# Attention probabilities divided by their sums on GpSimd before they are transposed, instead of the weighted values after

## The chip, the cores and the metric

The kernel runs on the 8 cores of one Trainium2 chip, one batch element on each core, with no exchange between cores. The time is device microseconds of the slowest core. PE is TensorE, DVE is VectorE, ACT is ScalarE, POOL is GpSimd, and SP is SyncE, which issues most DMAs.

## The reference

For each of 8 sequences of 512 rows of 512 numbers: a layer norm, 16 heads of 64 queries with one key and one value head shared by all, a null key and value ahead of the others, a relative bias from a small net, a causal softmax, and an output product with a second layer norm and the residual. Cut to what matters:

```python
xn = ln(x, g_norm)
q = (xn @ Wq).reshape(b, n, HEADS, DIM_HEAD).transpose(0, 2, 1, 3)
k, v = split(xn @ Wkv);  k, v = concat([null], k), concat([null], v)
q = l2norm(q) * q_scale;  k = l2norm(k) * k_scale
sim = einsum('bhid,bjd->bhij', q, k) * SCALE + attn_bias      # 16 x 512 x 513
sim = where(causal, -max, sim)
attn = softmax(sim, axis=-1)
out = einsum('bhij,bjd->bhid', attn, v)
return x + ln(out.transpose(0, 2, 1, 3).reshape(b, n, 1024) @ Wout, g_out)
```

## The kernel before

Every engine has its own queue, and one written list, `SCHEDULE`, sets the order of all of them: each engine walks through it and issues the entries that are its own (`name:number`, with `@scalar`, `@vector` or `@gpsimd` where an entry can go to several). Semaphores alone tie the engines together, so an instruction that waits holds up all that stands behind it in its engine's queue.

The heads are worked in 8 pairs. Of a pair p and its head h (0 or 1):

- `scores` (PE): eight tiles a pair, four per head, of 128 query rows by 512, 384, 256 and 128 keys (the causal part; the largest first), two half-precision matmuls each, into one of three banks `ps_s`.
- `add_bias` (DVE): adds the bias from `tb`, takes the row's extreme, writes the tile into a slot of `pr`. There are `HEADSLOTS` = 4 slots, one per head.
- `null_distance` (POOL), `null_exponent` (ACT): the null key's exponent. `exponent` (ACT): the tile's exponents in place, with their row sums into `rs`. `denominator` (POOL): row sum plus null exponent. `invert` (DVE): the reciprocal `rr`.
- `turn` (PE): the exponents are transposed in five groups a pair (`GROUP`), four tiles of 128 x 128 each, into two banks `ps_pt` in turn; `drain` (ACT or DVE) copies a group into one of four buffers `pts`.
- `pv` (PE): the values are weighed with the transposed exponents in three sets, both heads into the one bank `ps_o`.
- The division comes last. `spread` (POOL) copies the reciprocals over 64 columns a head into `rrw`, a sixth `turn` (`turn_sums`) transposes these four tiles, a sixth `drain` (`drain_sums`, ACT) copies them into `rb`, and `scale_out` (DVE) multiplies `ps_o` by `rb` into `of`. `hi_out` (ACT) rounds `of` to the matmul's high part, `lo_out` (POOL for six pairs, DVE for two) takes the rest. The second half of `spread` places the null probabilities in `pnat`.
- `out` (PE): 32 output products, (row tile, pair), three matmuls each (high x high, high x low, low x high).

The next pair's first `pv` waits until `scale_out` has read `ps_o`. In the same list, ahead of and beside the first pairs: the last projections of the queries (`project_q`, `turn_q`, `square_q`, `sum_q`, `root_q`, `scale_q`, `hi_q`, `lo_q`), and `null_values`, which multiplies the null value with the output weights. `null_key_weights` (POOL) and `null_weights` (DVE) earlier form products of the query weights with the null key, in four buffers `prod` laid over `of`, `rb`, `rrw` and `pr`.

The lines that the profile names most: 777 and 778 `scores`, 787 `turn`, 797 the transposed sums, 812 `pv`, 827 `out`, 756 `null_values`, 1051 `exponent`, 1064 and 1561 `drain` on ACT and DVE, 1071 the drain of the sums, 1078 `hi_out`, 488 `lo_out`, 1188 powers of -1/2, 1233 `null_scores`, 1248 `denominator`, 1255 `spread`, 1546 `add_bias`, 1554 `invert`, 1569 `scale_out`, 1217 `null_key_weights`.

Of the kernel before, what the change touches and what calls it, by code (L numbers as in the profile page):

```python
# [28 lines left out]
HEADSLOTS = 4  # L29
GROUPS = 5  # L30
TURNS = GROUPS + 1
# [52 lines left out]
    exponent:1 exponent:2 exponent:3 lo_q:5@gpsimd sum_q:6 null_distance:1 scores:3 lo_q:6@gpsimd null_scores:4 scores:4 scores:5
    add_bias:0 add_bias:1 add_bias:2 null_scores:5 null_scores:6 null_values:0 add_bias:3 first_null_values:0 scale_q:6 add_bias:4
    add_bias:5 add_bias:6 add_bias:7 turn:0 scores:6 scores:7 turn_q:4 project_q:7 null_exponent:0 exponent:4 exponent:5 hi_q:6
    exponent:6 drain_q:4 null_exponent:1 exponent:7 square_q:7 drain:0@vector drain:1@scalar add_bias:8 invert:0 sum_q:7 add_bias:9
    add_bias:10 invert:1 scale_q:7 add_bias:11 add_bias:12 denominator:0 denominator:1 turn:1 scores:8 turn_q:5 turn:2 turn:3
    scores:9 scores:10 pv:0 turn:4 scores:11 scores:12 scores:13 drain:2@scalar drain:3@scalar drain:4@vector root_q:7
    null_distance:2 spread:0 spread:1 exponent:8 exponent:9 exponent:10 drain_q:5 hi_wo:2 exponent:11 exponent:12 hi_q:7  # L90
    null_distance:3 lo_q:7@gpsimd denominator:2 denominator:3 null_distance:4 null_scores:7 add_bias:13 add_bias:14 add_bias:15
    add_bias:16 add_bias:17 scale_out:0 pv:1 scores:14 scores:15 turn:5 pv:2 scores:16 scores:17 drain:5 drain:6@vector add_bias:18
# [1646 lines left out]
```

## Time and profile before

| | us |
|---|---|
| median of the runs shown | 168.91 (168.75 to 169.07, 2 runs) |
| the profiled execution, own time | 170.29 |
| its span on core 3, the slowest | 168.5 |
| spans of the other cores | 164.7 to 167.2 |
| PE busy | 156.2 (93%) |
| DVE, ACT, POOL busy | 116.1, 106.6, 80.0 |

The profile is of one execution, on the core that took longest; times in it count from the first instruction of that core. Matmul ends are modelled, and matmuls are pipelined, so that a matmul's duration is longer than the distance to the next one's start. The chain of waits gives each piece only the time by which it moved the end.

### The profile page before, as it was taken

To read this page: it belongs to the slowest core of one execution; us is meant where nothing else is said; L and a number is where in the kernel's file an instruction comes from. 1 tells how busy PE (TensorE), PEld (TensorE's weight loads), DVE (VectorE), ACT (ScalarE), POOL (GpSimd) and SP (SyncE) were. 2 spreads that over 40 slices of the span, in tenths; PEclk is the share of its full clock that TensorE was granted. 3 is DMA by queue.
4 is the path that set the end of the run, shared out by engine and by line. 5 is a ranking of instruction groups with operands and counts; after the bars stand their busy time and mean duration, and the time that the engine had idled before them with its cause. 6 is when DMAs were issued, how large, how long until landed. Compare 5 with 4: busy or idle time off the path is not lost.

```text
span 168.5 us, 3218 instructions; the slowest of 8 cores (164.7 to 168.5 us)
## 1 busy us (share of the span) xinstructions
PE 156.2 (93%) x965; PEld 112.6 (67%) x965; DVE 116.1 (69%) x322; ACT 106.6 (63%) x260; POOL 80.0 (47%) x154
## 2 busy tenths in 40 slices
PE   1799999998999999699999999999999999999970
PEld 1789778886689876187466556576666847588850
DVE  3583899999996686834789689978277671310794
ACT  0681876337550678887999989876989948710000
POOL 6055503999959757624533389131135433030311
PEclk9999999889999999879999999999999999999996
DMA  3899915300005301017045221816080000000033
GB/s 69 189 272 223 286 36 170 145 0 0 6 6 132 121 4 31 2 30 250 0 125 159 51 106 40 246 27 191 4 215 3 0 8 2 0 4 0 0 117 132
DMA packets 8771, 14.32 MB, mean 85 GB/s; under 512 B 1307, under 2 KB 2160, under 8 KB 8754
## 3 DMA queue, kind: packets, MB, share of 16 engines
q1 hardware_dynamic: 8710, 14.11, 29.4%
q8 instruction: 8, 0.13, 0.4%
q14 instruction: 9, 0.07, 0.2%
q10 hardware_dynamic: 44, 0.01, 0.1%
HBM read 12.11 MB, written 1.09 MB: 78 GB/s over the span
## 4 chain that ended last, share of the span: by engine, by line
PE 69%; DVE 16%; issue 6%; POOL 2%; DMA 2%; ACT 1%; DVEq 1%; ACTq 0%; POOLq 0%
PE ps_o L812 10%; PE ps_pt L787 10%; PE ps_g L827 7%; PE ps_s L777 5%; PE ps_s L827 5%; PE ps_s L653 4%; PE ps_s L778 4%; PE ps_s L731 3%; PE ps_g L731 3%; PE ps_o L731 3%; PE ps_g L700 3%; PE ps_pt L797 2%; DMA vec<-L_cond_g 2%; DVE xt_lo L1452 2%; PE ps_g L756 2%
## 5 line engine op out<-in xcount | busy, mean ns | idle before, releaser
L1546 DVE CUSTOM_DVE_ANT_0 pr<-ps_s,tb,nsn 128x512 f32<-128x512 f32 (+1 forms) x64 | 33.5, 547 | 14.5 <-PE ps_s L778 13.5
L1051 ACT ACTIVATE pr<-pr,mn 128x512 f32<-128x512 f32 (+1 forms) x64 | 35.1, 551 | 0.3
L787 PE MATMUL ps_pt<-ident,pr 128*128 128x128 f32 x160 | 23.2, 278 | 0.1
L787 PEld LDWEIGHTS ps_pt<-ident,pr 128*128 128x128 f32 x160 | 18.4, 142 | 7.1 <-ACT pr L1051 3.1
L812 PE MATMUL ps_o<-pts,v 128*64 128x512 f32 (+3 forms) x128 | 21.6, 448 | 0.2 <-DVE pts L1561 0.2
L777 PE MATMUL ps_s<-ka,qa 128*128 128x512 f16 (+1 forms) x64 | 18.7, 306 | 1.4 <-DVE mn L1546 1.3
L778 PE MATMUL ps_s<-kb,qb 65*128 65x512 f16 (+1 forms) x64 | 18.7, 304 | 0.0
L1188 POOL TENSOR_TENSOR rq<-qssg,half 128x8 f32<-128x8 f32 x8 | 14.1, 1772 | 5.8 <-DVE qssg L1480 5.6
L1064 ACT ACTIVATE pts<-ps_pt 128x512 f32<-128x512 f32 x24 | 13.8, 590 | 4.3 <-PE ps_pt L787 3.9
L777 PEld LDWEIGHTS ps_s<-ka,qa 128*128 128x128 f16 x64 | 6.3, 99 | 10.9 <-DVE mn L1546 5.3
L1241 POOL TENSOR_TENSOR dn<-nsn,mn 128x4 f32<-128x4 f32 x16 | 3.1, 198 | 21.8 <-DVE mn L1546 21.8
L812 PEld LDWEIGHTS ps_o<-pts,v 128*64 128x64 f32 x128 | 7.3, 135 | 8.4 <-issue 8.0
L1561 DVE COPY pts<-ps_pt 128x512 f32<-128x512 f32 x16 | 10.9, 686 | 2.8 <-PE ps_pt L787 2.1
L653 PE MATMUL ps_s<-ident,avg 128*128 128x128 f32 x48 | 11.2, 392 | 1.7 <-POOL avg L1162 1.7
L1051 ACT ACTIVATION_READ_ACCUMULATOR pr<-pr,mn 128x1 f32 x64 | 12.1, 189 | 0.0
L653 PEld LDWEIGHTS ps_s<-ident,avg 128*128 128x128 f32 x48 | 9.4, 283 | 2.0 <-POOL avg L1162 1.7
L1255 POOL COPY rrw<-rr 128x256 f32<-128x256 f32 x16 | 6.3, 396 | 7.2 <-DVE rr L1554 7.0
L476 POOL TENSOR_TENSOR qn<-qf,qn 128x512 f16<-128x512 f32 x6 | 7.0, 1164 | 2.6 <-ACT qn L1014 2.6
L1014 ACT ACTIVATE qn<-qf 128x512 f16<-128x512 f32 x8 | 5.0, 627 | 5.0 <-PE ps_pt L746 2.9
L778 PEld LDWEIGHTS ps_s<-kb,qb 65*128 65x128 f16 x64 | 6.4, 100 | 1.6
L488 POOL TENSOR_TENSOR xt_lo<-of,xt_hi 128x512 fp32r<-128x512 f32 x3 | 3.8, 1280 | 7.5 <-ACT xt_hi L1078 7.5
L471 POOL TENSOR_TENSOR wq_lo<-qa,wq_hi 128x512 fp32r<-128x512 f32 x3 | 3.9, 1292 | 7.1 <-DVE wq_lo L471 6.9
(272 smaller groups left out, 401.5 us busy)
## 6 DMA issues: line engine op xcount, KB each, us to landing
tb<-bias_rows SPq DMA_DIRECT2D x8, 512.0 KB, 4.2
xs<-x SPq DMA_DIRECT2D x8, 256.0 KB, 4.2
qa<-L_cond_Wq SPq DMA_DIRECT2D x4, 512.0 KB, 12.4
xs<-L_cond_Wout SPq DMA_DIRECT2D x4, 512.0 KB, 4.6
pr<-L_cond_w SPq DMA_DIRECT2D x2, 512.0 KB, 7.8
qb<-qa SPq DMA_DIRECT2D x7, 128.0 KB, 2.3
out<-xs SPq DMA_DIRECT2D x3, 256.0 KB, 2.1
wkv_in<-L_cond_Wkv SPq DMA_DIRECT2D x1, 256.0 KB, 13.7
```

Of the source, the lines that this page charges most:

```text
L653: pe.matmul(net_banks[0][:, 0:P], avg[:], ident[:], start=True, stop=True)
L731: mm = pe.matmul(bank[:], xt[:, k, r], w[:, k, cols], start=k == 0 and xt is xt_hi and w is wq_hi, stop=k == KC - 1 and xt is xt_lo)
L777: pe.matmul(o, qa[:, 2 * p + h, r], ka[:, N - S_N[t]:], start=True, stop=False)
L778: pe.matmul(o, qb[p % 2][:, h, r], kb[0:DH + 1, N - S_N[t]:], start=False, stop=True).then_inc(qk_ps, 1)
L787: mm = pe.transpose(ps_pt[n % 2][:, col + (t - b) * P:col + (t - b + 1) * P], pr[:, slot(p, h), S_AT[t] + (t - b) * P:S_AT[t] + (t - b + 1 ...
L812: mm = pe.matmul(ps_o[h * DH:(h + 1) * DH, b * P:N], v[:, b, :], pts[:, (GROUPS * p + g) % PSLOTS, col:col + (T - b) * P], start=b == 0, s ...
L827: pe.matmul(end_banks[t][:], o(q)[:, r], w[:, q, :], start=q == 0 and w is wo_hi and o is ot_hi, stop=False)
L1051: act.activation(e, e, ACT.Exp, bias=mn[:, s, t:t + 1], scale=-1.0, accum_out=rs[:, s, t:t + 1]).then_inc(exp_done, 1)
L1064: act.activation(pts[:, n % PSLOTS, :], ps_pt[m % 2][:], ACT.Copy).then_inc(pt_drained[m % 2], 1)
L1188: pool.tensor_tensor(dst, src, half[0:dst.shape[0], 0:width], ALU.pow).then_inc(ready, 1)
L1546: dve.tensor_tensor_reduce(pr[:, s, S_AT[t]:S_AT[t] + S_N[t]], ps_s[i % SBANKS][:, 0:S_N[t]], tb[p % 2][:, h, 0:S_N[t]], 1.0, nsn[:, t, 2 ...
L1561: dve.tensor_copy(pts[:, n % PSLOTS, :], ps_pt[m % 2][:]).then_inc(pt_drained[m % 2], 1)
```

## The change

The exponents are divided by their sum where they lie, in `pr`, by a new POOL instruction per tile (`scale`, 64 in all), and only then transposed. So a transpose group waits for `scaled` instead of `exp_done`. The transposed sums, their drain and `scale_out` are gone, and `spread` keeps only its second half as `place_null`. `hi_out` reads `ps_o`, and `lo_out`, now on DVE for all pairs, takes the rest from `ps_o` too; the next pair's first `pv` waits for `lo_out` (`o_ready`). There are six slots instead of four. `null_key_weights` uses four smaller buffers in turn, all in `pr`. The written order of all engines from the first pairs on is a new one; 24 drains of groups are on ACT and 16 on DVE, as before. Three `lo_q` move from POOL to DVE. The new instruction works in place:

```diff
-HEADSLOTS = 4
+HEADSLOTS = 6
 GROUPS = 5
-TURNS = GROUPS + 1
+PRODS = 4
...
-    square_q:4 drain_q:1 square_q:5 drain_k:0 lo_k:0 lo_q:2@vector sum_q:4 lo_q:3@vector sum_q:5 lo_wo:1@vector scale_q:4 root_k:0
...
+    first_pair:0 scale_q:5 drain_q:3 hi_q:4 square_q:6 drain_v:0 hi_q:5 exponent:0 first_null_values:0 exponent:1 exponent:2
+    root_q:6 null_distance:0 sum_q:6 flip_v:0 scores:0 scores:1 scores:2 null_values:0 scores:3 scores:4 scores:5 scores:6 turn_q:4
+    project_q:7 scores:7 scores:8 scores:9 scores:10 scores:11 turn:0 turn:1 scores:12 add_bias:0 add_bias:1 add_bias:2 add_bias:3
+    scale_q:6 denominator:0 null_scores:4 null_scores:5 scale:0 scale:1 scale:2 scale:3 null_distance:1 add_bias:4 lo_q:5@vector
+    lo_q:6@vector invert:0 add_bias:5 add_bias:6 add_bias:7 add_bias:8 add_bias:9 denominator:1 scale:4 scale:5 scale:6 scale:7
+    invert:1 add_bias:10 drain:0@vector add_bias:11 hi_q:6 null_exponent:0 exponent:3 exponent:4 exponent:5 exponent:6 exponent:7
+    square_q:7 null_exponent:1 exponent:8 exponent:9 drain:1@scalar drain_q:4 null_distance:2 place_null:0 root_q:7 sum_q:7
+    null_exponent:2 exponent:10 exponent:11 drain:2@vector drain:3@vector drain_q:5 hi_q:7 exponent:12 exponent:13 scale_q:7 turn:2
...
+    hi_out:2 turn:15 turn:16 scores:36 scores:37 out:0 scores:38 scores:39 turn:17 turn:18 out:1 invert:7 lo_out:2 add_bias:36
+    add_bias:37 add_bias:38 add_bias:39 null_distance:9 scale:32 scale:33 denominator:9 scale:34 scale:35 place_null:7
+    drain:15@scalar drain:16@scalar hi_nvw:0 exponent:33 null_exponent:8 invert:8 exponent:34 drain:17@scalar exponent:35
+    drain:18@scalar add_bias:40 lo_nvw:0 add_bias:41 invert:9 add_bias:42 scale:36 scale:37 scale:38 scale:39 null_distance:10
+    drain:19@vector drain:20@vector add_bias:43 drain:21@vector add_bias:44 lo_out:3 turn:19 scores:40 scores:41 scores:42 pv:9
+    scores:43 pv:10 turn:20 scores:44 turn:21 pv:11 null_exponent:9 exponent:36 exponent:37 exponent:38 exponent:39 exponent:40
+    exponent:41 exponent:42 hi_out:3 turn:22 turn:23 denominator:10 drain:22@scalar null_exponent:10 drain:23@scalar exponent:43
+    exponent:44 drain:24@scalar exponent:45 exponent:46 add_bias:45 add_bias:46 add_bias:47 scores:45 scores:46 scores:47 turn:24
+    pv:12 pv:13 scores:48 scores:49 pv:14 turn:25 turn:26 out:8 scores:50 scores:51 scores:52 out:9 turn:27 scores:53 turn:28
...
+    null_distance:14 turn:30 turn:31 scores:59 scores:60 out:2 out:3 scores:61 scores:62 turn:32 turn:33 out:4 scores:63 turn:34
...
+    drain:35@vector denominator:15 place_null:15 scale:60 scale:61 scale:62 scale:63 pv:18 pv:19 turn:35 out:5 out:16 out:11 pv:20
+    turn:36 turn:37 hi_out:6 invert:15 drain:36@vector drain:37@scalar drain:38@scalar drain:39@scalar lo_out:6 lo_out:7 lo_null:0
...
             def turn_probs(p, g):
-                n = TURNS * p + g
-                pe.wait_ge(exp_done, 2 * T * p + T * (1 + max(h for h, _, _ in GROUP[g])))
+                n = GROUPS * p + g
+                pe.wait_ge(scaled, 2 * T * p + max(T * h + T - b for h, b, _ in GROUP[g]))
...
             def weigh_values(p, s):
...
-                    wait(pe, of_made, p)
+                    wait(pe, o_ready, p)
...
             def hi_out(p):
-                act.wait_ge(of_made, p + 1)
+                act.wait_ge(pv_done, len(PV_SETS) * (p + 1))
...
-                act.activation(ot_hi(p), of[:, p % 2, :], ACT.Copy).then_inc(oh_made, 1)
+                act.activation(ot_hi(p), ps_o[:], ACT.Copy).then_inc(oh_made, 1)
...
+            def scale_probs(p, i):
+
+                h, t = TILE_OF[i]
                 s = slot(p, h)
                 pool.wait_ge(rr_ready, 2 * p + h + 1)
-                wait(pool, pt_ps, TURNS * (p - 1))
-                pool.tensor_copy(rrw[:, p % 2, :, h * DH:(h + 1) * DH], rr[:, s, :].unsqueeze(2).broadcast_to([P, T, DH])
-                                 ).then_inc(rrw_ready, 1)
+                e = pr[:, s, S_AT[t]:S_AT[t] + S_N[t]]
+                pool.tensor_scalar(e, e, rr[:, s, t:t + 1], None, ALU.mult).then_inc(scaled, 1)
...
-            def scale_out(p):
-
-                dve.wait_ge(pv_done, 3 * p + 3)
-                m = TURNS * p + GROUPS
-                dve.wait_ge(pt_drained[m % 2], m // 2 + 1)
-                wait(dve, o_ready, p - 1)
-                dve.tensor_tensor(of[:, p % 2, :], ps_o[:], rb[:, p % 2, :], ALU.mult).then_inc(of_made, 1)
+            def lo_out(p):
+
+                dve.wait_ge(oh_made, p + 1)
+                dve.tensor_tensor(ot_lo(p), ps_o[:], ot_hi(p).bitcast(F32), ALU.subtract).then_inc(o_ready, 1)
```

## Rows read from the trace of the kernel before

**Rows 1.** Busy time by stage: stage, its length, engines (instructions), PEclk, DMA share, GB/s.

```profile
core 3: us, PE busy (x) PEld busy (x) DVE busy (x) ACT busy (x) POOL busy (x), PEclk, DMA share, GB/s
68.00:76.00 8.00, 7.23 (x40) 4.41 (x41) 4.94 (x18) 6.99 (x19) 4.06 (x6) 0.79 0.09 20
...
92.00:140.00 48.00, 47.76 (x334) 29.47 (x333) 34.46 (x114) 40.41 (x124) 20.18 (x49) 1.00 0.28 78
```

**Rows 2.** Waits of PE from 68 to 148 us: total, times, longest.

```profile
PE ps_s L777 <- DVE mn L1546: 1.3, 2, 1.0
```

**Rows 3.** The chain that ended last, in order of time: start, us, piece.

```profile
70.00 1.60 PE ps_g L756 x8
71.60 1.05 PE ps_pt L787 x4
...
83.89 0.66 PE ps_pt L797 x4
...
88.11 0.22 PE ps_s L777
...
95.27 1.00 PE ps_g L756 x8
...
98.78 1.01 PE ps_o L812 x4
...
103.69 0.71 PE ps_g L827 x3
...
145.60 0.44 PE ps_pt L797 x4
146.04 1.45 PE ps_o L812 x12
```

**Rows 4.** PE in order of time, at the start of the heads: start, duration.

```profile
68.52 0.23 PE L777 MATMUL ps_s<-ka,qa 128*128 128x128 f16 x1 [1.05 <-DVE mn L1546]
...
77.98 1.04 PE L787 MATMUL ps_pt<-ident,pr 128*128 128x128 f32 x8
```

**Rows 5.** ACT (first and last of one head's exponents) and POOL, in order of time.

```profile
68.80 0.72 ACT L1051 ACTIVATE pr<-pr,mn 128x512 f32<-128x512 f32 x1
...
70.90 0.19 ACT L1051 ACTIVATION_READ_ACCUMULATOR pr<-pr,mn 128x1 f32 x1
...
75.91 0.20 POOL L1233 TENSOR_TENSOR nsq<-nsr,rq 128x8 f32<-128x8 f32 x1
```

**Rows 6.** Groups of instructions: tiles and shapes, count, busy us, mean ns, idle before.

```profile
L1569 DVE TENSOR_TENSOR of<-ps_o,rb 128x512 f32<-128x512 f32 x8 | 5.5, 689 | 1.2 <-issue 1.1
...
L1255 POOL COPY rrw<-rr 128x256 f32<-128x256 f32 x16 | 6.3, 396 | 7.2 <-DVE rr L1554 7.0 <-issue 0.2
...
L1071 ACT ACTIVATE rb<-ps_pt 128x512 f32<-128x512 f32 x8 | 4.7, 587 | 2.0 <-PE ps_pt L797 1.8
...
L488 POOL TENSOR_TENSOR ot_lo<-of,ot_hi 128x512 fp32r<-128x512 f32 x3 | 3.9, 1287 | 2.9 <-ACT ot_hi L1078 2.9
...
L1248 POOL TENSOR_TENSOR den<-rs,pn 128x4 f32<-128x4 f32 x16 | 3.1, 199 | 5.6 <-ACT pr L1051 3.9 <-ACT pn L1057 1.6
...
L1554 DVE RECIPROCAL rr<-den 128x4 f32<-128x4 f32 x16 | 2.7, 173 | 3.3 <-POOL den L1248 3.3
...
L1078 ACT ACTIVATE xt_hi<-of 128x512 fp32r<-128x512 f32 x4 | 2.5, 628 | 1.0 <-DVE of L1569 1.0
...
L488 DVE TENSOR_TENSOR ot_lo<-of,ot_hi 128x512 fp32r<-128x512 f32 x1 | 0.7, 689 | 0.0
```

**Rows 7.** Groups on POOL: a one-input select, a fill, a two-input product.

```profile
L1184 POOL MEMSET pnat<- 128x512 f32 x1 | 0.5, 544 | 0.0
...
L1171 POOL TENSOR_SCALAR_AFFINE_SELECT flip<-flip 128x128 f32<-128x128 f32 x1 | 0.3, 293 | 0.1
...
L1217 POOL TENSOR_TENSOR pr<-qa,cast_rows 128x512 f32<-128x512 f32 x2 | 2.6, 1276 | 0.0
```

**Rows 8.** DVE and POOL in order of time, at 30 us.

```profile
30.21 0.84 DVE L1407 TENSOR_TENSOR ot_lo<-pts,ot_hi 128x512 fp32r<-128x512 f32 x1
...
30.46 1.74 POOL L1217 TENSOR_TENSOR rb<-qa,cast_rows 128x512 f32<-128x512 f32 x1
```

More of the change, by code:

```diff
@@ L84 @@
[L84 to L92, printed above, removed]
@@ L97 @@
-    scores:24 exponent:20 null_exponent:4 exponent:21 hi_out:0 exponent:22 exponent:23 hi_wo:3 null_exponent:5 drain:14@scalar
-    turn:12 turn:13 null_values:1 scores:25 scores:26 turn:14 null_distance:5 lo_out:0@gpsimd denominator:4 denominator:5
-    lo_wo:2@gpsimd scale_out:1 add_bias:26 add_null_values:0 add_bias:27 invert:4 exponent:24 hi_out:1 drain:15@scalar
-    null_distance:6 spread:4 spread:5 lo_wo:3@gpsimd null_distance:7 turn:15 scores:27 scores:28 turn:16 pv:6 exponent:25
-    exponent:26 exponent:27 hi_nvw:0 null_exponent:6 drain:16@vector drain:17 exponent:28 invert:5 add_bias:28 add_bias:29
@@ L102 @@
-    add_bias:30 add_bias:31 drain:18@vector scores:29 pv:7 scores:30 scores:31 turn:17 turn:18 pv:8 exponent:29 null_exponent:7
-    exponent:30 exponent:31 exponent:32 hi_out:2 drain:19@scalar scores:32 out:0 scores:33 scores:34 turn:19 turn:20 out:1 scores:35
-    scores:36 scale_out:2 add_bias:32 add_bias:33 lo_nvw:0 add_bias:34 denominator:6 lo_out:1@gpsimd add_bias:35 add_bias:36
-    lo_out:2@vector turn:21 scores:37 turn:22 pv:9 pv:10 scores:38 denominator:7 spread:6 spread:7 null_distance:8 invert:6 invert:7
@@ L110 @@
-    null_distance:11 turn:25 turn:26 scores:41 scores:42 turn:27 scores:43 turn:28 null_exponent:10 drain:27@scalar exponent:41
-    drain:28@scalar exponent:42 exponent:43 exponent:44 exponent:45 exponent:46 exponent:47 drain:29 drain:30@scalar drain:31@scalar
-    add_bias:46 add_bias:47 denominator:10 lo_out:3@gpsimd spread:10 denominator:11 out:8 scores:44 scores:45 pv:12 pv:13 pv:14
-    scores:46 turn:29 turn:30 scores:47 scores:48 out:9 out:10 scale_out:4 hi_out:3 hi_out:4 null_exponent:11 drain:32@vector
@@ L122 @@
-    scores:61 scores:62 scores:63 pv:19 turn:41 turn:42 pv:20 out:5 out:16 turn:43 exponent:61 exponent:62 null_exponent:15
-    exponent:63 drain:42@scalar drain:43@scalar drain:44@scalar hi_out:6 out:11 turn:44 turn:45 null_distance:15 denominator:15
-    spread:14 spread:15 drain:45@scalar drain:46@scalar hi_null:0 drain:47 invert:14 invert:15 scale_out:6 turn_null:0 pv:21 turn:46
-    turn:47 pv:22 pv:23 out:6 out:12 out:17 out:24 out:13 lo_out:6@vector lo_out:7@gpsimd lo_null:0 scale_out:7 stats_out:0
@@ new lines @@
+    turn:6 scores:20 scores:21 turn:7 turn:8 scores:22 scores:23 turn_q:7 turn:9 scores:24 denominator:3 lo_q:7@vector invert:3
+    add_bias:18 add_bias:19 add_bias:20 add_bias:21 scale:11 scale:12 scale:13 scale:14 hi_out:0 exponent:18 drain:5@scalar
+    drain:6@scalar drain:7@vector null_exponent:4 exponent:19 invert:4 null_distance:4 scale:15 denominator:4 scale:16 scale:17
+    scale:18 scale:19 null_scores:7 null_distance:5 lo_wo:2@gpsimd denominator:5 place_null:3 place_null:4 pv:3 pv:4 scores:25
@@ new lines @@
+    turn:10 turn:11 add_bias:22 lo_out:0 add_bias:23 drain:8@vector drain:9@vector add_bias:24 add_bias:25 add_bias:26 invert:5
+    hi_wo:2 drain_q:6 drain_q:7 exponent:20 null_exponent:5 exponent:21 exponent:22 exponent:23 scores:26 scores:27 pv:5 scores:28
+    scores:29 scores:30 null_values:1 exponent:24 exponent:25 drain:10@scalar hi_wo:3 hi_out:1 exponent:26 drain:11@vector
+    drain:12@scalar null_exponent:6 turn:12 scores:31 scores:32 turn:13 pv:6 turn:14 scores:33 scores:34 pv:7 pv:8 scores:35
```

125 lines of the change are left out of this document (51 added, 74 removed).

## The prediction

> **What bounds the kernel now.** I read the stages first [rows 1]. In the stage of the heads, 92 to 140 us, PE is busy for 47.76 of 48.00 us, at a granted clock of 1.00; DVE has 34.46, ACT 40.41, POOL 20.18. The reader is to see that nothing but PE is full, and that POOL has 28 us free. A busy PE is not a PE at its peak, so the second view is what PE waited for from 68 to 148 us [rows 2]: 1.3 us, in two waits, and otherwise almost nothing. The third is the chain that ended last [rows 3]: from 84 us on it is PE almost without a break, piece after piece. So in this stage a microsecond of work taken from PE's queue is a microsecond of time, as long as no piece behind it comes to wait. After the last weighing of values (146.04 plus 1.45, to 147.5 us) come 21 of the 32 output products, the four null products and the last norm; both orders have the same work there in nearly the same order, so the 21 us from 147.5 to the end of the 168.5 us span stay.
>
> The one weak place is the start. At 68.52 us PE stands idle for 1.05 us for the first `add_bias` [rows 4], and just behind it the granted clock is 0.79 on average from 68 to 76 us [rows 1], a mix of the two levels of 2.4 and 1.2 GHz. The eight matmuls of `null_values:0` take 1.60 us there, those of `null_values:1` at 95.27 us only 1.00 [rows 3].
>
> **Part by part: the transposed sums.** Eight `turn_sums` go, four transposes each. Their pieces on the chain are 0.66 us once, 0.59 twice and 0.44 five times (the first and the last of them: [rows 3]): 4.04 us, all of it on the path. With them goes ACT's `drain_sums`, 8 x 0.587 us, DVE's `scale_out`, 8 x 0.689, and POOL's spreading copies, 16 x 0.396 [rows 6]. These three lie beside PE and give nothing by themselves.
>
> **Scaling on GpSimd.** 64 new instructions, four per head with 512, 384, 256 and 128 elements a partition, each one tensor and one scalar per partition. No row of before has this operation on POOL. The nearest rows [rows 7]: a one-input select over 128 elements takes 0.293 us, a fill of 512 takes 0.544, and the one-input copy of 256 takes 0.396 [rows 6]. Select and copy give 0.29 + 0.81 ns per further element: 0.29, 0.40, 0.50, 0.60, together 1.8 us a head. The other end is a two-input product of 512, 1.276 us, against 0.199 for four elements [rows 6, 7]: 2.12 ns per element, 0.46, 0.73, 1.00, 1.28, together 3.5 us a head. I take 1.8, since the operation streams one tensor as select and copy do.
> Does it fit? In 92 to 140 us POOL's 20.2 us hold ten spreading copies (4.0) and five `lo_out` (5 x 1.29 = 6.4) that go; ten heads of scaling come, 18. That makes 28 of 48 us, or 45 at the upper price. So POOL is not full at my price, and nearly full at the other.
> The Trainium skill, "GPSIMD Engine Reference", section "Engine selection", speaks against the change: elementwise work belongs on VectorE, as GpSimd is about half as fast with two inputs, though about at line rate with one. Here the two-input subtraction does take 1.287 us on POOL and 0.689 on DVE [rows 6]; by the rule's first half the upper price would hold, and by its second the lower one. What the upper price would do is the slow rival below.
>
> **The wait that is added.** A transpose group now waits for `scaled` instead of `exp_done`. Between them stand `denominator` (0.199), `invert` (0.173) and up to four scalings (1.8): about 2.2 us and the hops between engines. Everything behind that group in PE's queue waits too. What covers it: six slots instead of four let the scores run further ahead.
> In the middle I worked out pair 4, head 0, from the end of `scores:35`. PE has ahead of `turn:20`: five groups (2.2 us), eight scores (a 512-wide one is two matmuls of 0.22 [rows 3], the others in proportion: 2.2), two output products (2 x 0.71) and two weighings (2 x 1.01): 7.8 us. The other chain: `exponent:35` stands behind `drain:17`, and so behind `turn:17`, 3.1 us into that work; drain and exponent 1.0, to 4.1; denominator and reciprocal, to 4.5; two scalings (1.1), to 5.6. POOL then stands at `denominator:9`, which needs `exponent:36` to `39`, a head's 2.3 us on ACT (68.80 to 71.09 us [rows 5]) behind a drain of 0.6 and a null exponent of 0.2: 7.4. Two more scalings: 8.1. So the group comes 0.3 us late. Other heads have more room; I take 0.2 a pair for pairs 3 to 7, 1.0 us in all, with bounds of 0 and 0.8 a pair (the latter with the two-input price).
> At the end, between `scores:63` and `turn:37`, PE has 6 us of work; the last exponents, denominator, reciprocal and four scalings need some 4.4: covered.
>
> **The start.** `null_values:0` is moved ahead of `scores:3`, into PE's idle 1.05 us, and the scores run on to `scores:12` before the groups of head 1. But `turn:2` now needs head 1 scaled. The last exponent of head 0 ended at 71.09 us [rows 5]; the new order puts two ACT operations of 512 columns ahead of it (0.6 each [rows 6]): 72.3. Denominator, two `null_scores` (four operations, the first of which is in [rows 5], 0.9 with their gaps), four scalings: 75.2. Null distance, null exponent, denominator, reciprocal for head 1: 76.0. Four scalings: 77.8, some 78.2 with the hops. The trace has `turn:2` at 77.98 us [rows 4]. So the start costs about what it gives: I take 0, with bounds of 1.9 us to the good (idle and low clock both gone; the slow matmuls from 70 us on cost 0.6 on `null_values:0` and 0.6 on `turn:0`, 1.05 us in place of 0.44 [rows 3], so that with some of the idle 1.3 us 1.9 is the most) and 2 us to the bad (PE's idle is only moved to 77 us, and the clock falls there).
>
> **High and low part from PSUM.** `hi_out` reads `ps_o` instead of `of`; 0.63 from SBUF, 0.59 for a PSUM read of this size [rows 6], so no change. `lo_out` goes from POOL (six of eight, 1.29 us) to DVE (0.69). DVE thus loses eight `scale_out`, has six more `lo_out` and three `lo_q`: 8 - 9 = one operation of 0.7 us more in the whole run, beside 13.5 us of spare in 92 to 140 us alone. But `ps_o` is one bank: the next pair's first weighing waited for one DVE operation (0.69), and now waits for `hi_out` and then `lo_out` (0.63 + 0.69, each in its engine's queue). Shortest cover: `pv:11` to `pv:12`, three groups and three scores, 2.0 us. It fits if ACT comes at once.
> `null_key_weights` rotates four buffers instead of reusing full ones; its new wait is for a sum that in the trace is long done by then. Nothing.
> Three `lo_q` move to DVE. They read two SBUF tensors while POOL scales. The row that bears on it: a POOL product beside such a DVE subtraction took 1.74 us instead of 1.28, the DVE one 0.84 instead of 0.69 [rows 6 to 8]. Three such meetings cost 0.5 us each on POOL at the most, in the start's bound. By the Trainium skill, "SBUF — State Buffer", section "Who interferes with whom", a DVE instruction with two SBUF inputs and a GpSimd one that reads SBUF exclude each other, while `add_bias` and the new `lo_out`, with one SBUF input, are free of it; by that rule the scaling keeps its price through the stage.
>
> **The sum.** Against the profiled execution (span 168.5, own time 170.29 us): -4.0 (sums) + 0 (start) + 1.0 (late groups) = -3.0, so 167.3. The median of the runs shown is 168.91; the same -3.0 gives 165.9 us, 1.8% faster. 2% (3.4 us) is about what a measurement of this kernel can tell from no change.
>
> **Rivals.**
> *POOL at the two-input price (slower).* Start: two heads in series, 2 x 1.7 = +3.3 us; five late pairs at 0.8 = +4.0; with the sums gone, -4.0 + 3.3 + 4.0 = +3.3: 172.2 us. It decides from a 512-wide scaling of some 0.93 us on, where the line from -3.0 (0.60) to +3.3 (1.28) crosses zero. For it: per-partition scalars are a second operand, and no row shows it. Against: three kinds of one-input rows lie together. Chance 0.18.
> *The bank held too long.* If ACT is within a head's exponents (2.3 us) when `pv` ends, the next weighing comes up to 2.3 + 1.3 - 2.0 = 1.6 us late. At 0.4 for each of seven pairs: about 3 us, and the gain is gone: 168.9. For it: ACT is the second busiest engine. Against: most pairs have 4 us and more between. Chance 0.15.
> *The start gains as well.* Idle and low clock both gone: -3.0 - 1.9 = -4.9, 164.0 us. For it: the filler stands just where PE was idle. Against: the new wait near 77 us. Chance 0.15.
> *The forecast*, 165.9, with its own range 164.5 to 167.4: chance 0.52, of which 0.22 lies below 165.5.
>
> So faster by over 2%: 0.22 + 0.15 = 0.37; within 2%: 0.30 + 0.15 = 0.45; slower: 0.18. The range, 163.6 to 172.0 us, leaves out some 0.05 below and 0.13 above.
>
> **What would show it.** PE: no line of `turn_sums`, and PE still near 48 of 48 us in the middle. POOL: the 512-wide scaling near 0.6 us (1.28 makes the slow rival). Waits of the transposes on POOL's scaling: under 1.5 us in all from 84 us on. `turn:2` within 1 us of where it was, and the granted clock about it. Waits of the first weighing of a pair on `lo_out`: next to none. I am wrong if POOL's price is off, or if PE's waits on POOL are many small ones that add up.

## The result, and the profile after

The changed kernel takes 202.8 us (median of 11 runs, 201.94 to 203.9) against 168.82 us in the runs of the kernel before beside it: ratio 1.2007, 95% interval 1.1973 to 1.204. It is 34 us slower where the forecast was 3 us faster; the time lies 31 us above the top of the range. The span of the profiled execution is 201.1 us, with 198.4 to 201.1 on the eight cores.

The stages come first again: length of the stage, then PE, PEld, DVE, ACT and POOL busy (instructions), granted clock, DMA share, GB/s. The middle stage here runs from 68 us to the end of the last weighing of values, which the profile after has at 180.0 us and the prediction had, for before, at 147.5.

```profile
0.00:68.00 68.00, 64.00 (x371) 52.00 (x371) 53.81 (x135) 39.12 (x65) 44.08 (x62) 0.97 0.46 105
68.00:180.02 112.02, 84.60 (x498) 51.56 (x496) 53.51 (x172) 63.04 (x186) 84.99 (x123) 0.88 0.23 55
180.02:201.10 21.08, 15.78 (x67) 12.42 (x67) 10.29 (x19) 1.18 (x2) 2.96 (x8) 0.95 0.14 51
```

The first 68 us and the last 21 us are what they were. All of the loss is in the heads: 112.0 us for what took 147.5 - 68 = 79.5. POOL is busy for 85 of these 112 us, as long as PE itself, and the clock is 0.88 on average. PE is idle for 27.4 us. What it waited for, from 68 to 180 us (total, times, longest):

```profile
PE ps_pt L780 <- POOL pr L1227: 24.5, 14, 2.4
PE ps_s L770 <- DVE mn L1523: 1.9, 5, 0.7
PE ps_pt L780 <- ACT pts L1044: 0.7, 1, 0.7
PE ps_o L796 <- ACT pts L1044: 0.5, 1, 0.5
```

In before there was one line of 1.3 us [rows 2]. Now 24.5 of the 27.4 us are transposes that wait for the scaling on POOL. The chain that ended last agrees: before, it was PE piece after piece from 84 us on [rows 3]; now, in shares of the span by engine and then by line:

```profile
POOL 36%; PE 31%; DVE 13%; issue 10%; ACT 5%; DMA 1%; DVEq 0%; ACTq 0%; POOLq 0%
POOL pr L1227 30%; PE ps_pt L780 6%; PE ps_s L646 4%; PE ps_s L724 3%; PE ps_g L811 3%; PE ps_o L724 3%; PE ps_g L693 3%; PE ps_s L811 2%; ACT pr L1031 2%; PE ps_o L796 2%; DVE xt_lo L1430 1%; PE ps_g L724 1%; POOL den L1219 1%; DVE pts L1401 1%; DVE xs L1575 1%
```

30% of 201.1 us is 60 us of scaling on the chain. The groups of the new instruction (tile, shape, count, busy us, mean ns, idle before) show why:

```profile
L1227 POOL TENSOR_SCALAR pr<-pr,rr 128x512 f32<-128x512 f32 x16 | 25.0, 1564 | 5.4 <-DVE rr L1531 5.3
...
L1227 POOL TENSOR_SCALAR pr<-pr,rr 128x384 f32<-128x384 f32 x16 | 20.3, 1269 | 0.0
L1227 POOL TENSOR_SCALAR pr<-pr,rr 128x256 f32<-128x256 f32 x16 | 14.7, 922 | 0.0
...
L1227 POOL TENSOR_SCALAR pr<-pr,rr 128x128 f32<-128x128 f32 x16 | 9.6, 601 | 0.0
```

A head costs 1.56 + 1.27 + 0.92 + 0.60 = 4.36 us. The prediction took 1.8 and had 3.5 as its upper end. POOL's own timeline at the start of the heads (start, duration, instruction, idle before):

```profile
72.30 4.28 POOL L1227 TENSOR_SCALAR pr<-pr,rr 128x512 f32<-128x512 f32 x4
...
77.56 4.26 POOL L1227 TENSOR_SCALAR pr<-pr,rr 128x512 f32<-128x512 f32 x4 [0.31 <-DVE rr L1531]
```

Two heads in series, each 4.3 us (a line of the timeline sums the four shapes under the first one's). `turn:2`, which needs the second, starts at 81.88 us instead of 77.98 [rows 4], and then goes at half the clock:

```profile
76.63 1.97 PE L780 MATMUL ps_pt<-ident,pr 128*128 128x128 f32 x8 [1.81 <-POOL pr L1227]
...
81.88 1.97 PE L780 MATMUL ps_pt<-ident,pr 128*128 128x128 f32 x8 [2.42 <-POOL pr L1227]
```

The same eight transposes took 1.04 us in before [rows 4]. They follow a wait of PE in both places. In 8 us stages:

```profile
76.00:84.00 8.00, 4.95 (x22) 3.92 (x23) 3.19 (x10) 4.10 (x12) 7.31 (x11) 0.52 0.47 129
...
100.00:108.00 8.00, 6.76 (x46) 2.97 (x44) 5.53 (x18) 6.20 (x18) 7.92 (x13) 0.99 0.29 84
108.00:116.00 8.00, 6.46 (x36) 3.38 (x36) 3.02 (x10) 4.46 (x16) 7.21 (x11) 0.79 0.34 84
```

The granted clock is 0.52 where PE had 3 us of idle, almost all of it the lower level of 1.2 GHz; POOL is busy for 7.3, 7.9 and 7.2 of 8 us.

### The profile page after: what moved, and what is told of

Read it like the earlier page. It is cut to its first block, busy times and chain, and to the rows that moved or that the text cites. A ratio compares the mean times of both kernels' runs of the same rounds, so it can differ in the third digit from the quotient of the medians.

```text
span 201.1 us, 3147 instructions; the slowest of 8 cores (198.4 to 201.1 us)
## 1 busy us (share of the span) xinstructions
PE 164.4 (82%) x933; PEld 116.0 (58%) x933; DVE 117.6 (58%) x323; ACT 103.3 (51%) x252; POOL 132.0 (66%) x193
## 4 chain that ended last, share of the span: by engine, by line
POOL 36%; PE 31%; DVE 13%; issue 10%; ACT 5%; DMA 1%; DVEq 0%; ACTq 0%; POOLq 0%
POOL pr L1227 30%; PE ps_pt L780 6%; PE ps_s L646 4%; PE ps_s L724 3%; PE ps_g L811 3%; PE ps_o L724 3%; PE ps_g L693 3%; PE ps_s L811 2%; ACT pr L1031 2%; PE ps_o L796 2%; DVE xt_lo L1430 1%; PE ps_g L724 1%; POOL den L1219 1%; DVE pts L1401 1%; DVE xs L1575 1%
## 5 line engine op out<-in xcount | busy, mean ns | idle before, releaser
L1227 POOL TENSOR_SCALAR pr<-pr,rr 128x512 f32<-128x512 f32 (+1 forms) x64 | 68.8, 1089 | 5.4 <-DVE rr L1531 5.3
L780 PE MATMUL ps_pt<-ident,pr 128*128 128x128 f32 x160 | 29.3, 328 | 25.2 <-POOL pr L1227 24.5
L780 PEld LDWEIGHTS ps_pt<-ident,pr 128*128 128x128 f32 x160 | 21.9, 168 | 34.2 <-POOL pr L1227 30.4
L1044 ACT ACTIVATE pts<-ps_pt 128x512 f32<-128x512 f32 x24 | 13.9, 591 | 20.7 <-PE ps_pt L780 17.1
L796 PE MATMUL ps_o<-pts,v 128*64 128x512 f32 (+3 forms) x128 | 23.0, 479 | 0.5 <-ACT pts L1044 0.5
L770 PE MATMUL ps_s<-ka,qa 128*128 128x512 f16 (+1 forms) x64 | 20.4, 328 | 2.0 <-DVE mn L1523 1.9
L771 PE MATMUL ps_s<-kb,qb 65*128 65x512 f16 (+1 forms) x64 | 19.9, 327 | 0.0
L1531 DVE RECIPROCAL rr<-den 128x4 f32<-128x4 f32 x16 | 2.8, 176 | 14.7 <-POOL den L1219 14.4
L1219 POOL TENSOR_TENSOR den<-rs,pn 128x4 f32<-128x4 f32 x16 | 3.7, 231 | 10.9 <-ACT pr L1031 10.2
L1188 POOL TENSOR_TENSOR pr<-qa,cast_rows 128x512 f32<-128x512 f32 x8 | 10.5, 1340 | 0.0
L1037 ACT ACTIVATE pn<-dn 128x4 f32<-128x4 f32 x16 | 3.2, 200 | 10.9 <-POOL dn L1212 10.8
## 6 DMA issues: line engine op xcount, KB each, us to landing
pr<-L_cond_w SPq DMA_DIRECT2D x2, 512.0 KB, 10.2
```

Of the source, the lines that this page charges most:

```text
L770: pe.matmul(o, qa[:, 2 * p + h, r], ka[:, N - S_N[t]:], start=True, stop=False)
L771: pe.matmul(o, qb[p % 2][:, h, r], kb[0:DH + 1, N - S_N[t]:], start=False, stop=True).then_inc(qk_ps, 1)
L780: mm = pe.transpose(ps_pt[n % 2][:, col + (t - b) * P:col + (t - b + 1) * P], pr[:, slot(p, h), S_AT[t] + (t - b) * P:S_AT[t] + (t - b + 1 ...
L796: mm = pe.matmul(ps_o[h * DH:(h + 1) * DH, b * P:N], v[:, b, :], pts[:, (GROUPS * p + g) % PSLOTS, col:col + (T - b) * P], start=b == 0, s ...
L1044: act.activation(pts[:, n % PSLOTS, :], ps_pt[n % 2][:], ACT.Copy).then_inc(pt_drained[n % 2], 1)
L1227: pool.tensor_scalar(e, e, rr[:, s, t:t + 1], None, ALU.mult).then_inc(scaled, 1)
```

## The experiments

Theory 1: POOL's price for the scaling is the whole cause; POOL has become the bound, and what the new order does otherwise is about as forecast. Theory 2: the new order costs time at any price, by its waits (the bank of `ps_o`, six slots, the start). Theory 3: DVE's SBUF reads slow POOL down. Ratios are against the kernel before on the same chip; its medians there were 168.52, 168.70 and 168.92 us.

**One: four columns.** Same order, same instructions, same waits, but each scaling touches only the first four elements of its tile. Nearly all of the division is left out.

```diff
-                e = pr[:, s, S_AT[t]:S_AT[t] + S_N[t]]
+                e = pr[:, s, S_AT[t]:S_AT[t] + 4]
```

> The changed kernel, but each scaling on POOL multiplies only the first 4 columns of its tile, so most of the division is left out; all waits, all orders and the held bank stay. Theory 1 (the price of the scaling on POOL, 1.56 us for 512 columns, makes the loss): POOL's scalings fall to about 0.2 us each, and the time to 163 to 168 us, the saving that was forecast. Rival (the added wait chain from the denominator to the transposes, the new order, or the one bank held for two operations makes the loss, whatever a scaling costs): 175 us or more.

Measured: 165.97 us, ratio 0.9856 (0.9831 to 0.9882). The group of the scaling, PE's waits from 68 to 180 us, and the middle stage, which ends at 143.45 us here:

```profile
L1227 POOL TENSOR_SCALAR pr<-pr,rr 128x4 f32<-128x4 f32 x64 | 18.0, 295 | 5.7 <-DVE rr L1531 5.5
```

```profile
PE ps_s L770 <- DVE mn L1523: 1.8, 4, 0.7
PE ps_pt L780 <- POOL pr L1227: 0.2, 1, 0.2
PE ps_pt L780 <- ACT pts L1044: 0.2, 1, 0.2
```

```profile
68.00:143.45 75.45, 72.62 (x504) 44.63 (x500) 53.24 (x176) 62.73 (x187) 35.39 (x124) 1.00 0.37 81
```

At 1.18 us a head the order is faster than before. That the time is that of the forecast (165.9) to a tenth of a microsecond is in part chance, as the forecast reckoned with 1.8 us a head; the terms are taken apart below. Theory 2 falls as the cause of the loss: no weighing of values waits for `lo_out`, and the clock stays at 1.00. Set against the changed kernel the stage shows where 36.6 us went (112.02 - 75.45). PE's idle grows from 2.8 to 27.4 us, which is 24.6. PE's busy time for the same work grows from 72.62 to 84.60, which is 12.0, at a clock of 0.88 in place of 1.00. So a third of the loss shows as PE's own work at a lower clock, which came with the gaps.

**Two: the same division as a two-input product.** The reciprocal is broadcast as a second tensor.

```diff
-                pool.tensor_scalar(e, e, rr[:, s, t:t + 1], None, ALU.mult).then_inc(scaled, 1)
+                pool.tensor_tensor(e, e, rr[:, s, t:t + 1].broadcast_to([P, S_N[t]]), ALU.mult).then_inc(scaled, 1)
```

> The changed kernel, with each scaling on POOL written as a product of two tensors, the second the reciprocal broadcast along the row. Theory 1: a two-input product of 512 takes 1.28 us, a head 3.5 us in place of 4.36, so with POOL as the bound 16 heads give back some 14 us: 186 to 191 us. The prediction's slow rival, which took these prices, would give 172. Rival on the price (a per-partition operand costs what it costs in either form): no change, 202.

Measured: 176.85 us, ratio 1.0488 (1.0452 to 1.0524). The expected time was missed, because an operand that is one column, broadcast along the row, is cheaper than the one of [rows 7], which changes along the row:

```profile
L1227 POOL TENSOR_TENSOR pr<-pr,rr 128x512 f32<-128x512 f32 x16 | 16.6, 1040 | 5.6 <-DVE rr L1531 5.3
L1227 POOL TENSOR_TENSOR pr<-pr,rr 128x384 f32<-128x384 f32 x16 | 13.2, 827 | 0.0
L1227 POOL TENSOR_TENSOR pr<-pr,rr 128x256 f32<-128x256 f32 x16 | 9.8, 613 | 0.0
L1227 POOL TENSOR_TENSOR pr<-pr,rr 128x128 f32<-128x128 f32 x16 | 6.4, 401 | 0.0
```

2.88 us a head, and PE's waits on it are 7.5 us. A product with two tensor operands is a third cheaper than the one with a scalar.

**Three: the scaling on DVE**, right behind `invert`, all four tiles (of the written order, one stretch).

```diff
-                pool.tensor_scalar(e, e, rr[:, s, t:t + 1], None, ALU.mult).then_inc(scaled, 1)
+                dve.tensor_scalar(e, e, rr[:, s, t:t + 1], None, ALU.mult).then_inc(scaled, 1)
...
-    denominator:2 scale:8 null_scores:6 scale:9 place_null:1 place_null:2 scale:10 null_distance:3 invert:2
+    denominator:2 null_scores:6 place_null:1 place_null:2 null_distance:3 invert:2 scale:8 scale:9 scale:10 scale:11
```

> The changed kernel, with the scalings taken from POOL's queue and put on DVE, the four of a head right behind its reciprocal; nothing else moved. Theory 1: POOL is free again and DVE, with 54 us busy of the 80 us of the heads, gets 16 heads of 1.0 us (two elements a cycle) to 1.9 us (one): 164 to 171 us. Rival (the wait chain itself): 175 us or more, as the order was written for scalings on another engine.

Measured: 180.35 us, ratio 1.0695 (1.0657 to 1.0734). Theory 1 missed here, and its rival held. The price was within the range, the queue was not thought of:

```profile
L1530 DVE TENSOR_SCALAR pr<-pr,rr 128x512 f32<-128x512 f32 x16 | 8.0, 498 | 0.6
```

```profile
PE ps_s L771 <- DVE mn L1514: 10.6, 9, 1.5
```

```profile
92.00:140.00 48.00, 41.27 (x273) 23.66 (x272) 39.86 (x133) 36.23 (x108) 10.54 (x32) 0.96 0.33 80
```

The head costs 1.54 us, a third of POOL's price, and DVE is busy for 39.9 of 48 us. But the four scalings stand ahead of the `add_bias` that frees a score bank, so the scores wait for DVE. A queue that is 83% busy makes its neighbours wait: 10.6 us of PE's here.

**Four and eight: the price by itself.** Behind the last work of the kernel before, POOL runs a row of single instructions on whole tiles that nobody reads afterwards. First the forms at hand; then, in the same run and not shown, the four widths on DVE and on ACT.

```diff
+            pool.tensor_scalar(region(0, 512), region(0, 512), one, None, ALU.mult).then_inc(probed, 1)
+            pool.tensor_scalar(region(1, 512), region(1, 512), 0.5, None, ALU.mult).then_inc(probed, 1)
+            pool.tensor_scalar(region(2, 512), pts[:, 0, :], one, None, ALU.mult).then_inc(probed, 1)
+            pool.tensor_copy(region(3, 512), pts[:, 0, :]).then_inc(probed, 1)
+            pool.tensor_tensor(region(4, 512), region(4, 512), one.broadcast_to([P, 512]), ALU.mult).then_inc(probed, 1)
+            pool.tensor_scalar(region(5, 4), region(5, 4), one, None, ALU.mult).then_inc(probed, 1)
+            pool.tensor_scalar(region(6, 512), region(6, 512), one, one, ALU.mult, ALU.add).then_inc(probed, 1)
```

> The kernel before, with a row of single operations behind its last work, one after the other: on POOL a product of 512 columns with a per-partition scalar in place, with a constant in place, with a per-partition scalar from another tile, a copy, a two-input product with a broadcast operand, a product of 4 columns, and product plus sum with two per-partition scalars; then products with a per-partition scalar of 512, 384, 256 and 128 columns on DVE and on ACT. If the per-partition scalar makes the price, the constant takes about 0.6 us and the first 1.56; if it is the operation, both take 1.56. If working in place makes it, the third is the cheap one. DVE: 0.35 us for 512 at two elements a cycle, 0.6 at one; ACT 0.6.

Measured, in the order of the code (POOL in order of time):

```profile
164.11 1.58 POOL L1311 TENSOR_SCALAR pr<-pr,rr 128x512 f32<-128x512 f32 x1 [0.21 <-POOL crs L1194]
165.66 1.49 POOL L1312 TENSOR_SCALAR pr<-pr 128x512 f32<-128x512 f32 x1
167.13 1.56 POOL L1313 TENSOR_SCALAR pr<-pts,rr 128x512 f32<-128x512 f32 x1
168.64 0.61 POOL L1314 COPY pr<-pts 128x512 f32<-128x512 f32 x1
169.22 1.04 POOL L1315 TENSOR_TENSOR pr<-pr,rr 128x512 f32<-128x512 f32 x1
170.24 0.30 POOL L1316 TENSOR_SCALAR pr<-pr,rr 128x4 f32<-128x4 f32 x1
170.52 0.77 POOL L1317 TENSOR_SCALAR pr<-pr,rr 128x512 f32<-128x512 f32 x1
```

Behind the kernel's work the scaling takes 1.58 us, and 1.56 into another tile with DVE idle beside it, the same as in the middle of the heads (1.56): theory 3 falls as the cause. A constant in place of the reciprocal (1.49) or another tile as output changes next to nothing. What changes it is the last row: the same instruction with a second arithmetic step takes half the time. The 512-wide scaling took 0.49 us on DVE, in the middle of what was expected, and 0.72 on ACT, where 0.6 was. The second row of probes takes that apart:

```diff
+            pool.tensor_scalar(region(0, 512), region(0, 512), one, zero[:], ALU.mult, ALU.add).then_inc(probed, 1)
...
+            pool.tensor_scalar(region(4, 512), region(4, 512), one, 0.0, ALU.mult, ALU.add).then_inc(probed, 1)
+            pool.tensor_scalar(region(5, 512), region(5, 512), one, 1.0, ALU.mult, ALU.mult).then_inc(probed, 1)
+            pool.tensor_scalar(region(6, 512), region(6, 512), one, one, ALU.mult, ALU.mult).then_inc(probed, 1)
+            pool.tensor_scalar(region(7, 512), region(7, 512), one, None, ALU.add).then_inc(probed, 1)
```

> The kernel before, with single operations on POOL behind its last work: product and sum with two per-partition scalars over 512, 384, 256 and 128 columns; then over 512 columns a product with a per-partition scalar and a constant added, the same and a constant multiplied, two products with per-partition scalars, and one sum with one per-partition scalar. If an empty second step makes the high price, all but the last take 0.77 us for 512 and the last 1.56; if it takes two operands from memory, those with a constant take 1.5 too.

```profile
163.94 0.76 POOL L1310 TENSOR_SCALAR pr<-pr,rr,zero 128x512 f32<-128x512 f32 x1 [0.22 <-POOL crs L1192]
...
166.30 0.69 POOL L1314 TENSOR_SCALAR pr<-pr,rr 128x512 f32<-128x512 f32 x1
166.97 0.69 POOL L1315 TENSOR_SCALAR pr<-pr,rr 128x512 f32<-128x512 f32 x1
167.65 0.76 POOL L1316 TENSOR_SCALAR pr<-pr,rr 128x512 f32<-128x512 f32 x1
168.38 1.57 POOL L1317 TENSOR_SCALAR pr<-pr,rr 128x512 f32<-128x512 f32 x1
```

One step costs 1.57 us as a sum and 1.58 as a product; two steps cost 0.69 with a constant in the second and 0.76 with a column. The empty second step is what is dear.

**Five: the changed kernel with a second step**, adding a column of zeros.

```diff
-                pool.tensor_scalar(e, e, rr[:, s, t:t + 1], None, ALU.mult).then_inc(scaled, 1)
+                pool.tensor_scalar(e, e, rr[:, s, t:t + 1], zero[:], ALU.mult, ALU.add).then_inc(scaled, 1)
```

> The changed kernel, with each scaling on POOL given a second step, a sum with a column of zeros: the probe took 0.77 us for 512 columns with two per-partition operands and 1.58 with one. Theory 1 (time follows POOL's price per head): 0.77 and some 0.65, 0.53, 0.42 make 2.4 us a head, between the 1.18 us of four columns (165.97) and the 2.88 us of two inputs (176.85): 169 to 173 us. If the cheap price was the probe's alone, 200 us.

Measured: 172.53 us, ratio 1.0223 (1.0176 to 1.0271), as expected, with 768, 662, 555 and 448 ns, 2.43 us a head. PE's waits on POOL are 4.7 us. One argument of one instruction gives back 30 of the 34 us.

**Six: the 512-wide tile on DVE**, the other three on POOL as in five, each engine with its own semaphore.

```diff
                     invert(*divmod(i, 2))
+                    for t in range(T - 1, T - 1 - 1, -1):
+                        scale_large(*divmod(i, 2), t)
```

> As the kernel with the second operand on POOL, but the 512-wide tile of each head is scaled by DVE right behind its reciprocal (0.50 us each). POOL is left with some 1.6 us a head, DVE gets 0.5 more. Theory 1: 166 to 169 us, at or below the kernel before. Rival (DVE's queue is the next bound: with all four tiles on it the time was 180): 171 or more.

Measured: 170.74 us, ratio 1.0116 (1.0069 to 1.0163). Better than five, and still not where it was expected. PE's waits on POOL went to 1.7 us, those on `add_bias` came up to 4.2, as in the third run. And POOL pays for its neighbour, as both engines in order of time show:

```profile
101.12 0.49 DVE L1547 TENSOR_SCALAR pr<-pr,rr 128x512 f32<-128x512 f32 x1
```

```profile
101.22 0.46 POOL L1245 TENSOR_TENSOR pnat<-pn,rr 128x12 f32<-128x12 f32 x1
...
103.82 0.21 POOL L1245 TENSOR_TENSOR pnat<-pn,rr 128x12 f32<-128x12 f32 x1
```

The same small product takes 0.46 us beside the scaling on DVE and 0.21 without it; the 384-wide scaling, which often starts beside DVE's, takes 867 ns on average, 662 in five.

**Seven: the kernel before without its transposed sums.** `turn_sums`, `drain_sums` and the spreading copies are taken out of the old order; `scale_out` multiplies by a tile that is not filled, so the division is left out.

```diff
-                    else:
-                        turn_sums(p)
...
-                dve.tensor_tensor(of[:, p % 2, :], ps_o[:], rb[:, p % 2, :], ALU.mult).then_inc(of_made, 1)
+                dve.tensor_tensor(of[:, p % 2, :], ps_o[:], rb[:, 0, :], ALU.mult).then_inc(of_made, 1)
```

> The kernel before, with its order, without the transposed sums, their drain and the spreading copies; the weighted values are multiplied by a stale tile in their place, so the division is left out. This is the first term of the sum alone: by the chain it is worth 4.0 us, so 164.5 us. Rival (the transposes lie beside waits and PE has little to gain): 167 or more.

Measured: 166.09 us, ratio 0.9815 (0.9751 to 0.9879), that is 2.6 us by the medians, 2.0 to 4.2 by the interval, of 168.7: between the expected 164.5 and the rival's 167. In the profiled executions the end of the last weighing moves from 147.5 to 143.7 us, by 3.8, but 0.9 of that lies ahead of `turn:2` (77.98 us in before, 77.04 here), and the first transposed sums come behind it. From `turn:2` to the end of the last weighing it is 69.5 us in before and 66.7 here, on the profiled cores and on those with a full clock alike: 2.8 us. PE's waits behind `turn:2` were 0.4 us in before and are 1.1 here; of the lines from 68 to 180 us, 0.3 of the first lie ahead of it:

```profile
PE ps_s L777 <- DVE mn L1539: 0.8, 3, 0.3
PE ps_o L812 <- DVE pts L1554: 0.6, 2, 0.4
```

**Nine: a constant as second step.**

```diff
-                pool.tensor_scalar(e, e, rr[:, s, t:t + 1], None, ALU.mult).then_inc(scaled, 1)
+                pool.tensor_scalar(e, e, rr[:, s, t:t + 1], 0.0, ALU.mult, ALU.add).then_inc(scaled, 1)
```

> The changed kernel with a second step on POOL's scaling, the sum with a constant zero: by the last probe 0.69 us for 512 columns, some 2.1 us a head. Theory 1 (time follows POOL's price per head, 5.2 us of time per us of price between 1.18 and 2.43): 170 to 171.5 us. Rival: 172.5 as with the column of zeros, if a few tenths a head no longer matter.

Measured: 168.12 us, ratio 0.9971 (0.994 to 1.0002), better than expected: no difference from before that can be told, and 34.7 us less than the changed kernel. The price, PE's waits, and the stage from 92 to 140 us:

```profile
L1227 POOL TENSOR_SCALAR pr<-pr,rr 128x512 f32<-128x512 f32 x16 | 11.1, 693 | 5.7 <-DVE rr L1531 5.7
```

```profile
PE ps_pt L780 <- POOL pr L1227: 2.7, 4, 1.3
PE ps_s L770 <- DVE mn L1523: 1.4, 4, 0.6
```

```profile
92.00:140.00 48.00, 47.09 (x316) 28.62 (x313) 32.00 (x108) 38.54 (x122) 32.84 (x80) 1.00 0.35 78
```

2.13 us a head (693, 587, 480, 373 ns). PE is full again and the clock is 1.00, as in [rows 1]. `turn:2` starts at 77.62 us and has waited 1.32 us for POOL. This is the best version here that does the whole division, and it does not beat before.

**Ten, in two forms: one head more of lead.** The ninth kernel, but `scores`, `add_bias`, `exponent`, `scale` and the four small steps of a head come one head earlier in every queue, from head 2 on in the first form and from head 4 on in the second; `turn`, `drain` and `pv` stay. One stretch of the order, in the first form:

```diff
-    pv:1 pv:2 turn:5 scores:19 turn:6 scores:20
+    pv:1 pv:2 turn:5 scores:23 turn:6 scores:24
```

> The same cheap scaling, and from the second pair on the scores, biases, exponents, denominators and scalings of all engines stand one head earlier in the written order, against the transposes, drains and weighings. Theory 1a (at the cheap price POOL has room, and what is left is latency): PE's waits on POOL go, 166 to 169 us. Rival 1b (POOL's queue is full even so, 35 of 48 us busy with in-order waits): 170 to 173.

> As the one before, but the lead of one head begins with the third pair, so that the start keeps its order. If the waits of the start (2 to 3 us on POOL) weigh more than what the earlier lead costs there: slower than the one before by 1 to 2 us. If the lead crowds the start: faster by as much.

Measured: 178.43 us, ratio 1.0557 (1.0461 to 1.0652), and 178.02 us, ratio 1.0533 (1.0434 to 1.0631): about ten microseconds slower than the ninth and no different from each other, which neither expectation had. Waits of PE and DVE from 68 to 180 us in the first form, then DVE's on the bias table in the second:

```profile
PE ps_s L771 <- DVE mn L1524: 5.6, 9, 2.7
...
DVE pr L1524 <- DMA tb<-bias_rows: 4.7, 2, 3.3
...
PE ps_o L797 <- ACT pts L1045: 2.5, 1, 2.5
...
PE ps_pt L781 <- POOL pr L1228: 1.1, 1, 1.1
```

```profile
DVE pr L1524 <- DMA tb<-bias_rows: 6.1, 2, 4.2
```

The wait on POOL did shrink, from 2.7 to 1.1 us. But `add_bias` a head earlier wants its bias table earlier, of which two pairs fit in SBUF, and it waits for the transfer (0.8 us in the ninth). That this transfer makes the ten microseconds is read from these waits and was not tested by itself. So these two runs say nothing clean on the lead, only that this new order does not give it.

**Eleven: that lead at the full price** (one step, from head 2 on).

> The changed kernel at its own price of 4.36 us a head, with the lead of one head. Theory 1 (POOL is full: two heads of 4.36 and some 2 us of small operations and waits a pair, for eight pairs): no change from a longer lead, 198 to 204 us. Rival (the latency from the denominator to the transposes is what costs): 185 or less.

Measured: 199.15 us, ratio 1.1805 (1.1689 to 1.1921), as expected: with a head's more lead 3.7 of 34 us come back. PE's waits on POOL do fall, from 24.5 to 3.2 us, but those on `add_bias` and on ACT's drains come up to 20.7, and POOL is as busy from 68 to 180 us as it was (84.5 us, 85.0 in the changed kernel). That speaks for POOL's work being too much and not too late; since this order brings the waits of run ten with it, it is no proof.

## Why the prediction was wrong

**The step that failed is the price of the scaling on GpSimd**: "I take 1.8, since the operation streams one tensor as select and copy do". It costs 4.36 us a head. The copy, measured directly, is indeed 0.61 for 512 elements; the instruction with one scalar step is 1.56, two and a half times that, and above the upper end too (1.28, a two-input product). Both ends were taken from instructions of another kind, and the true price lay outside them. That this is the cause, and not the order, is shown by changing the price alone:

| us a head on POOL | time, us | run |
|---|---|---|
| 1.18 | 165.97 | four columns (one) |
| 2.13 | 168.12 | constant step (nine) |
| 2.43 | 172.53 | column of zeros (five) |
| 2.88 | 176.85 | two inputs (two) |
| 4.36 | 202.8 | the changed kernel |

Sixteen heads: from 1.18 to 2.13 POOL does 15.2 us more and the time grows by 2.2, so most of it is covered. From 2.13 to 2.43 it is 4.8 for 4.4; from 2.43 to 2.88, 7.2 for 4.3; from 2.88 to 4.36, 23.7 for 26.0. From about 2.1 us a head on, 0.6 to 1.1 us of each microsecond of POOL's work go into the time. Part of that is the clock: from 76 to 84 us the slowest core was granted 1.00 in run nine, 0.79 in five, 0.63 in two and 0.52 in the changed kernel.

**The slow rival had the right mechanism and wrong numbers.** "POOL at the two-input price" gave 172.2 at 3.5 us a head; the run with 2.88 already took 176.85. Its point of decision, 0.93 us for the 512-wide tile, was too high: 0.693 gives no difference from before (0.9971), 0.768 a ratio of 1.0223. By the rival's own line, 2.88 us a head should have given some 170.0 us. At the start PE waits 2.5 us for POOL in run two, about as reckoned, but the clock falls behind it: the one core of the profiled execution that kept a full clock took 172.9 us, the slowest 175.2. And the five late pairs at 0.8 us were too few: behind 84 us, run two has nine waits on POOL with 5.1 us at 2.88 us a head, more than the 4.0 reckoned for 3.5, and the changed kernel has twelve with 20.2 us. The rival took each pair as late once. But POOL's queue is in order: `denominator` of the next head stands behind the scalings of this one, its exponents stand behind drains that wait for the transposes, which wait for the scalings. In the changed kernel POOL waited 10.2 us for `exponent` and 5.3 for `invert` while PE waited 24.5 for POOL. It is a ring, and the waits fit a delay that is passed on and not caught up; no run shows that by itself. The estimate "28 of 48 us, or 45 at the upper price" asked whether POOL's work fits in a sum of busy time. That was the wrong question: in run five POOL is busy for 35.14 us of 92 to 140, and the time is 1.8 to 2.7% longer already.

**The transposed sums**: -4.0 us forecast; 2.6 by the medians of run seven and 2.8 in its trace. The way was right, and 4.0 lies within the interval, but by the trace the term was 1.2 us too large: 0.7 us of what went came back as waits on DVE, which the pieces of the chain could not show, and the rest is not explained.

**The start**: forecast as neither gain nor loss, with `turn:2` near 78.2 us. The forecast read it from core 3, whose clock is 0.79 from 68 to 76 us [rows 1]. On cores 0, 4, 6 and 7 of the same execution it is 1.00, and `turn:2` begins at 75.1 to 75.7 us; here core 6:

```profile
68.00:76.00 8.00, 7.86 (x62) 5.74 (x62) 4.35 (x16) 7.30 (x23) 4.09 (x12) 1.00 0.38 110
```

In run one `turn:2` begins at 76.1 to 77.3 us and in run nine at 77.2 to 77.6, with the clock at 1.00 from 68 to 84 us on all cores. The first idle of 1.05 us is gone, but other waits have come: from 60 to 84 us PE of core 0 waits 1.5 us in before, 2.0 in run one and 2.8 in run nine, 1.4 of these for POOL. So with a full clock on both sides the start costs 0.5 to 1.3 us, within the forecast's bounds but not nothing. The "bad" bound, idle that is only moved to 77 us and a clock that falls there, is what the changed kernel shows, at more than its size: `turn:2` begins at 81.6 to 81.9 us, some 6 us later than on the cores of before with a full clock, and the clock from 76 to 84 us is 0.50 to 0.66.

**The late groups**: 1.0 us at 1.8 us a head. In run nine, at 2.13, PE's waits on POOL behind 84 us are 1.4 us in three; in run one, at 1.18, there are none. So this term was sized about right.

**The forecast at its own price**: the runs with 1.18 and 2.13 us stand at ratios of 0.9856 and 0.9971; two thirds of the way along the line between them, 1.8 us would be at 0.993, an estimate: 1.2 us faster rather than 3.0, or 167.7 us, just past the end of the forecast's own range (167.4). Of the 1.8 us between, 1.2 are the sums and the rest is mostly the start. The terms as measured come out near the whole, by another estimate: -2.8 + 0.5 = -2.3 us in run one and -2.8 + 1.3 + 1.4 = -0.1 in run nine, where cores with a clock of 0.99 or more took 163.4 and 165.5 us against 165.7 in before.

**High and low part from PSUM**: `hi_out` takes 587 and 592 ns in its two groups and `lo_out` on DVE 686, as costed (0.59 to 0.63, and 0.69). The rival "the bank held too long" falls: in no run did a pair's first weighing wait for `lo_out`, though its bank is now held for both.

**Contention**: by the Trainium skill, "SBUF — State Buffer", section "Who interferes with whom", DVE work with one SBUF input leaves GpSimd alone outside DVE's two-port modes, which `tensor_scalar` can enter. The traces agree on both halves: four scalings in a row take 4.25 to 4.28 us on POOL wherever they stand in the changed kernel, and 0.21 us becomes 0.46 beside DVE's `tensor_scalar` in run six.

## What to carry to other kernels

Before work is moved to another engine, its price there is wanted for that very instruction, with its number of steps and operands; rows of neighbouring kinds did not bound it, and a probe behind the kernel's last work gives it in one run. When the receiving engine's queue is part of a ring with the engine that is full, ask for the slack of one turn of the ring and not for its busy share: here about 2.1 us a head were mostly covered, and past that 0.6 to 1.1 us of each microsecond came out, the clock's fall included. An edit that removes work from the bound can still be worth nothing: at 2.13 us a head the gain from the sums is used up by the start and the late groups. And a profile of one core can hold a low clock that other cores of the same execution do not have; a stage's clock is to be read on all cores before a term is built on it.
